# Another order of the setup and of the first two steps in a graph-convolution kernel

### What does this kernel compute?

```python
def hypergraph_conv(x, adj, W, b):
    H = (adj != 0).astype(x.dtype)
    w = adj.reshape(N, -1)[:, :C]            # first row of adj
    xw = jnp.einsum('ncd,hd->nch', x, W)
    Dn = jnp.einsum('nce,ne->nc', H, w);  Dn = jnp.where(Dn > 0, 1.0 / Dn, 0.0)
    Be = H.sum(axis=1);                   Be = jnp.where(Be > 0, 1.0 / Be, 0.0)
    m = Be[:, :, None] * jnp.einsum('nce,nch->neh', H, xw)
    return Dn[:, :, None] * jnp.einsum('nce,neh->nch', H, m) + b

u = layernorm(x)
h = layer_norm(relu(hypergraph_conv(u, adj, W1, b1)), gamma, beta)
x = x + u + hypergraph_conv(h, adj, W2, b2)
x = x + fp8_product(layernorm(x), ffn_weight)   # one scale from the amax of all graphs
```

### Which lines change?

No operation is added to or taken from the arithmetic. On the DMA queues, fetch_adj(1) goes from SyncE's queue to ScalarE's, behind u_high(0); ScalarE's queue waits for the first adj before it fetches gamma, beta, b2, b1 (now fourth) and the feed-forward weight. On GpSimd the beta product with W2 comes ahead of the statistics of graph 1. On ScalarE the sums over W2 come ahead of step 0. On VectorE the magnitudes of W1, b1 and the feed-forward weight are taken in different places, the statistics of graph 1 come before scale_w1, make_u(1) before make_mask(1), the magnitudes of W2 before the last make_h of step 0, scale_w2 after the first statistics tile of graph 2, and finish_w2 behind both z_low of step 1. On TensorE the transposes of W1 come first, and the maxima of W1 between the hi and lo edge sums; the maximum of the feed-forward weight goes with those of W2.

```diff
 (SyncE)
             transpose_mask(0)
-            fetch_adj(1)
             fetch_x(2)
 (GpSimd)
-            x_inverse_std(1)
             pool.wait_ge(beta_in, 16)
             nc.gpsimd.tensor_tensor(w2b, w2_raw, beta_row.unsqueeze(1).to_broadcast([PART, DT, F]), ALU.mult).then_inc(w2b_done, 1)
+            x_inverse_std(1)
 (ScalarE)
             act.dma_start(edge_rows[0:G, :], edge_w_dram).then_inc(edge_in, 16)
-            act.dma_start(b1_all[:, :], b1.partition_broadcast(PART)).then_inc(b1_in, 16)
+            act.wait_ge(adj_fetched, 16)
             act.dma_start(gamma_row, gamma.partition_broadcast(PART)).then_inc(gamma_in, 16)
             act.dma_start(beta_row, beta.partition_broadcast(PART)).then_inc(beta_in, 16)
             act.dma_start(b2_all[:, :], b2.partition_broadcast(PART)).then_inc(b2_in, 16)
+            act.dma_start(b1_all[:, :], b1.partition_broadcast(PART)).then_inc(b1_in, 16)
...
             u_high(0)
+            act.wait_ge(H_done, 1)
+            act.dma_start(adj_in, adj_dram[1]).then_inc(adj_fetched, 16)
...
-            def centre_w2():
+            def sum_w2():
                 act.wait_ge(w2g_done, 1)
                 for o in range(DT):
                     nc.scalar.activation(w2g[:, o, :], w2g[:, o, :], ACT.Copy, accum_out=w2_sum[:, o:o + 1]).then_inc(w2_sum_done, 1)
+
+            def centre_w2():
...
+            sum_w2()
 
             def step(n):
 (VectorE)
-            def row_magnitudes():
+            def w1_magnitude():
                 dve.wait_ge(w1_in, 16)
                 nc.vector.tensor_reduce(w_amax[:, 0:1], w1_raw, AX.XY, ALU.max, apply_absolute_value=True).then_inc(amax_rows, 1)
-                dve.wait_ge(ffn_in, 16)
-                nc.vector.tensor_reduce(w_amax[:, 3:4], ffn_raw, AX.X, ALU.max, apply_absolute_value=True).then_inc(amax_rows, 1)
+
+            def b1_magnitude():
                 dve.wait_ge(b1_in, 16)
...
             def w2_magnitudes():
                 dve.wait_ge(w2c_done, DT)
                 nc.vector.tensor_reduce(w_amax[:, 1:2], w2g, AX.XY, ALU.max, apply_absolute_value=True).then_inc(w2_amax_rows, 1)
+                dve.wait_ge(ffn_in, 16)
+                nc.vector.tensor_reduce(w_amax[:, 3:4], ffn_raw, AX.X, ALU.max, apply_absolute_value=True).then_inc(w2_amax_rows, 1)
...
             make_mask(0)
-            row_magnitudes()
             edge_weights()
+            w1_magnitude()
+            x_statistics(1)
             scale_w1()
-            x_statistics(1)
+            b1_magnitude()
 
             def step(n):
...
-                if n == 1:
-                    finish_w2()
                 if live(n - 2):
                     v_stats(n - 2, 0)
...
                 if live(n):
                     z_low(n, 1)
+                if n == 1:
+                    finish_w2()
                 if live(n - 1):
                     scale_xw(n, 0)
+                if n == 0:
+                    make_u(n + 1)
                 if live(n + 1):
                     make_mask(n + 1)
...
-                if live(n + 1):
+                if 0 < n < G - 1:
                     make_u(n + 1)
                 if live(n):
                     make_h(n, 1)
                     make_h(n, 2)
-                    make_h(n, 3)
                 if n == 0:
                     w2_magnitudes()
+                if live(n):
+                    make_h(n, 3)
                 for j in range(TILES):
...
+                    if n == 0 and j == 0:
+                        scale_w2()
...
-                if n == 0:
-                    scale_w2()
 (TensorE)
             def first_edge_sums():
+                transpose_w1()
                 pe.wait_ge(consts_done, 5)
                 pe.wait_ge(H_done, 1)
                 pe.wait_ge(u_hi_done, 1)
                 for j in range(TILES):
                     edge_sums(0, j, ("hi",), last=False)
-                transpose_w1()
+                first_maxima()
                 pe.wait_ge(u_lo_done, 1)
                 for j in range(TILES):
                     edge_sums(0, j, ("lo",))
-                first_maxima()
...
             def prepare_w2():
-                pe.wait_ge(w2_amax_rows, 2)
-                pe.wait_ge(a_done, 1)
+                pe.wait_ge(w2_amax_rows, 3)
+                pe.wait_ge(a_done, 2)
+                on_all_partitions(ffn_amax_early_bank[:, 0:PART], w_amax[:, 3:4])
                 on_all_partitions(w2_amax_bank[:, 0:PART], w_amax[:, 1:2])
```

More of the change, by code:

```diff
@@ L181, in adjacency_gnn_then_fp8_ffn @@
         bias_bank = bank[1][:, 2 * PART:4 * PART]
+        ffn_amax_early_bank = bank[2]
         vT_banks = [psum[:, 4 + 2 * p:6 + 2 * p, :] for p in range(2)]
@@ L707, in scale_w1 @@
                 link(nc.vector.tensor_reduce(w_amax_all[:, 0:1], amax_bank[:, 0:PART], AX.X, ALU.max))
-                link(nc.vector.tensor_reduce(w_amax_all[:, 3:4], amax_bank[:, PART:2 * PART], AX.X, ALU.max))
                 link(nc.vector.tensor_scalar(w_safe[:, 0:1], w_amax_all[:, 0:1], WEIGHT_FLOOR, None, ALU.max))
@@ L730, in scale_w2 @@
                 link(nc.vector.tensor_reduce(w_amax_all[:, 1:2], w2_amax_bank[:, 0:2 * PART], AX.X, ALU.max))
+                link(nc.vector.tensor_reduce(w_amax_all[:, 3:4], ffn_amax_early_bank[:, 0:PART], AX.X, ALU.max))
                 link(nc.vector.tensor_scalar(w_safe[:, 1:2], w_amax_all[:, 1:2], WEIGHT_FLOOR, None, ALU.max))
@@ L890, in first_maxima @@
             def first_maxima():
-                pe.wait_ge(amax_rows, 2)
+                pe.wait_ge(amax_rows, 1)
                 pe.wait_ge(edge_copied, 1)
-                on_all_partitions(amax_bank[:, 0:PART], w_amax[:, 0:1])
-                on_all_partitions(amax_bank[:, PART:2 * PART], w_amax[:, 3:4]).then_inc(amax_T, 1)
+                on_all_partitions(amax_bank[:, 0:PART], w_amax[:, 0:1]).then_inc(amax_T, 1)
             def first_edge_sums():
+                transpose_w1()
                 pe.wait_ge(consts_done, 5)
```

### Where does the old version spend its time?

One profiled execution on the slowest core, in us unless ns is written; L12 is line 12 of the kernel. 1 busy time (PEld: TensorE's weight loads), 2 busy tenths in 40 slices (PEclk: granted clock), 3 DMA queues, 4 the chain that ended last, 5 costly groups with the idle time before them and its releaser, 6 DMA issues.

```text
span 516.1 us, 9900 instructions
## 1 busy us (share of the span) xinstructions
PE 453.2 (88%) x3485; PEld 329.4 (64%) x3485; DVE 406.8 (79%) x1106; ACT 297.5 (58%) x643; POOL 380.4 (74%) x381
## 2 busy tenths in 40 slices
PE   3578999999999999999999999999999996746663
PEld 2325676776766767676867777777777764634441
DVE  4787777879798888888888797978887763569995
ACT  1358475766665756565857676675848583143330
POOL 3469687877787878787878787878797753149994
PEclk9878999999999999999999999999999998869996
DMA  8728465654454546474656556373524211003444
GB/s 289 212 51 194 108 136 136 114 142 104 121 126 125 121 117 131 107 139 89 153 111 142 151 95 172 75 174 74 153 53 72 52 43 41 1 0 137 163 161 192
DMA packets 111553, 61.63 MB, mean 119 GB/s; under 512 B 103808, under 2 KB 104704, under 8 KB 109456
## 3 DMA queue, kind: packets, MB, share of 16 engines
q1 hardware_dynamic: 110624, 59.79, 46.9%
q10 hardware_dynamic: 880, 1.21, 0.8%
HBM read 27.43 MB, written 8.39 MB: 69 GB/s over the span
## 4 chain that ended last, share of the span: by engine, by line
PE 64%; DVE 21%; ACT 6%; issue 4%; DMA 3%; POOL 1%; ACTq 0%; POOLq 0%; SPq 0%; DVEq 0%
PE banks L878 7%; PE banks L930 6%; PE banks L947 6%; PE banks L948 6%; PE banks L949 6%; PE banks L931 5%; PE banks L955 4%; PE banks L956 4%; PE banks L957 4%; PE banks L965 4%; PE banks L966 4%; PE banks L978 3%; PE banks L977 3%; DVE x L859 3%; DVE r_parts L854 3%
## 5 line engine op out<-in xcount | busy, mean ns | idle before, releaser
L362 POOL TENSOR_TENSOR r_parts<-h,r_parts 128x512 f16<-128x512 f32 x64 | 75.7, 1185 | 26.8 <-ACT r_parts L452 24.9
L437 ACT ACTIVATE v<-x,rows 128x256 f32<-128x256 f32 x64 | 34.7, 591 | 67.9 <-POOL rows L354 67.9
L947 PE MATMUL banks<-w_hi,rT_hi 128*128 128x256 f16 x256 | 70.5, 276 | 3.0 <-DMA rT_lo<-r_parts 3.0
L948 PE MATMUL banks<-w_lo,rT_hi 128*128 128x256 f16 x256 | 70.6, 276 | 0.0
L949 PE MATMUL banks<-w_hi,rT_lo 128*128 128x256 f16 x256 | 70.5, 275 | 0.0
L358 POOL TENSOR_TENSOR rT_lo<-rT_hi,rT_lo 128x512 f16<-128x512 f32 x32 | 37.4, 1167 | 37.4 <-ACT rT_lo L442 37.4
L965 PE MATMUL banks<-rT_lo,H 128*128 128x256 f16 x256 | 58.5, 278 | 2.3 <-POOL rT_lo L358 2.3
L878 PE MATMUL banks<-u_hi,H 128*128 128x257 f16 x256 | 58.0, 285 | 2.2 <-DVE H L599 2.2
L966 PE MATMUL banks<-rT_lo,H 128*128 128x256 f16 x256 | 58.4, 277 | 0.0
L930 PE MATMUL banks<-HT,m_hi 128*128 128x512 f16 x128 | 50.4, 394 | 8.0 <-DVE m_lo L609 7.6
L424 ACT ACTIVATE m_hi<-banks,rows 128x256 f16<-128x256 f32 x64 | 28.9, 472 | 48.7 <-DVE rows L605 48.7
(11 more groups left out here) (159 smaller groups left out, 1219.3 us busy)
## 6 DMA issues: line engine op xcount, KB each, us to landing
v<-in_adj_dram SPq DMA_DIRECT2D x16, 1024.0 KB, 5.9
x<-in_x_dram SPq DMA_DIRECT2D x16, 512.0 KB, 6.5
out_dram<-x SPq DMA_DIRECT2D x16, 512.0 KB, 2.6
v<-in_L_gnn_W_dram SPq DMA_DIRECT2D x2, 512.0 KB, 11.7
rT_hi<-r_parts SPq DMA_TRANSPOSE x64, 3.1
rT_lo<-r_parts SPq DMA_TRANSPOSE x64, 2.4
b_all<-in_L_gnn_b_dram ACTq DMA_DIRECT2D x1, 256.0 KB, 6.7
v<-in_L_gnn_gamma_dram ACTq DMA_DIRECT2D x1, 256.0 KB, 7.6
```

The lines of the kernel that those rows point to most:

```text
L362: nc.gpsimd.tensor_tensor(r_lo[:, t, :], h[:, t, :], r_hi[:, t, :], ALU.subtract).then_inc(r_lo_done, 1)
L947: nc.tensor.matmul(dst, rT_hi[:, t, k, :], w2_hi[:, k, :], start=(k == 0), stop=False)
L948: nc.tensor.matmul(dst, rT_hi[:, t, k, :], w2_lo[:, k, :], start=False, stop=False)
```

### How fast was the old version?

| | |
|---|---|
| median of 3 runs | 519.0 us |
| the profiled execution | 517.88 us, span 516.1 us |
| TensorE busy | 453.2 us (88%) |
| VectorE busy | 406.8 us (79%) |
| GpSimd busy | 380.4 us (74%) |
| ScalarE busy | 297.5 us (58%) |
| TensorE busy from 0 to 50 us, by tens | 1.09, 8.39, 6.38, 7.15, 7.71 us |
| TensorE busy from 50 to 100 us, by tens | 9.98, 10.00, 10.00, 10.00, 10.00 us |
| chain that ended last | TensorE 64%, VectorE 21%, ScalarE 6%, DMA 3%, GpSimd 1% |

### What was predicted before the run?

It took TensorE, busy without gaps in steady steps, as the bound, so idle time in the first two steps moves the end. Gains of 6.5 us less 4.2 us lost, net about 2 us: 519.0 becomes 517.0 us, range 514.0 to 520.8.

### Faster or slower?

Change in run time: -1.1%.

| | kernel before | changed kernel |
|---|---|---|
| median of 4 (lowest to highest) | 518.9 us (517.71 to 520.44) | 513.4 us (512.78 to 513.94) |
| ratio of the times, 95% interval | | 0.9892 [0.9862, 0.9922] |
| span of the profiled execution | 516.1 us | 511.0 us |
| measured again later, beside its variants | 518.24 us | 516.86 us (514.97 to 518.01), 0.9966 [0.9946, 0.9986] |

The change makes the kernel faster, by 5.5 us (1.1%) in the first measurement and by 1.4 us (0.3%) in the second; neither interval reaches 1. The difference between the two is part of what had to be explained.

A forecast was written before the change was run, and what follows sets the result against it.

The forecast's parts named there:

- The first wait, 3 us off: TensorE idle 3.89 us before graph 0's node sums: VectorE no longer waits 2.35 us for the ffn weight; about 3 us off.
- The second and third waits, 1.5 and 0.5 us off: TensorE idle 2.85 us before graph 0's product with W1, 2.29 us before W2 maxima: 1.5 and 0.5 us off.
- The clock, 1.5 us back: Matmuls last 0.58 us after the 2.85 us gap, later 0.38; shorter gaps give back about 1.5 us.
- the 2.85 us wait: TensorE's idle time before graph 0's product with W1, before the change.
- The new wait on w2_lo, 4.2 us lost: After graph 1's node sums, finish_w2 behind both z_low: about 2.6 us wait plus 1.6 us slow matmuls, together 4.2 us.
- the 2.3 us of the forecast's sum: Over the first two steps: gains of 6.5 us against a loss of 4.2 us, net given as about 2 us.
- The strongest way to the other side: GpSimd's W2 products overlap scale_w1, late b1 holds VectorE before first m_lo: gains 2.5 us, time 520.7 us; slower 0.24.

### Why was the forecast off: the clock, and waits it did not have?

The change makes the kernel faster because TensorE's waits in the first two steps get shorter and because its clock then stays high, which is worth nearly as much: TensorE starts the edge sums of graph 1 at 35.86 us instead of 44.55, and of these 8.7 us 3.45 go with the clock (1.27, 1.68 and 0.50 us in the three stretches before them) and the other 5.2 us come from the shorter waits; the edge sums themselves give 1.06 us of clock more. Step 1 then loses 6.5 us again, of which 2.65 us are the wait for w2_lo. The forecast was 517.0 us; the time was 513.4 us, and 516.86 us when it was measured again.

- **The first wait, 3 us off.** The size held: the node sums of graph 0 started 3.19 us earlier. The forecast's main reason was that VectorE no longer waits for the feed-forward weight. Moving its magnitude alone gave 518.35 us and node sums at 23.47 us instead of 23.62, so that reason is too narrow. The new lists without the new queues took 515.94 us, with node sums at 22.01 us; the new queues without the lists took 518.58 us. The lists carry the gain; which of their moves does it was not tried one by one.
- **The second and third waits, 1.5 and 0.5 us off.** They fell by 1.35 and 0.70 us. The forecast's ground for the second was that w1_lo, the low part of W1, meets less of GpSimd's work. That does not hold: it still took 3.49 us beside GpSimd, in both kernels, and was only earlier.
- **The clock, 1.5 us back: the step that failed.** The forecast priced one slow phase, the one behind the 2.85 us wait. Four stretches were slow, with a mean granted clock of 0.54 to 0.76 of 2.4 GHz, so partly at the lower level of 1.2; after the change three of them ran at 1.00, and together they took 4.5 us less. That the clock alone brings time was shown without taking any work away: filling TensorE's idle stretches of the old kernel with useless matmuls took it from 518.24 to 515.74 us. The 4.5 us themselves are read from the two profiles.
- **The new wait on w2_lo, 4.2 us lost.** It held: 2.65 us of wait and 1.50 us of slow matmuls behind it. Putting finish_w2 back ahead of z_lo took 515.51 to 512.96 us; moving it late in the old kernel cost 5.5 us. That slow matmuls follow this wait is not the rule, though: in a second profile of the changed kernel through_w2 ran at full clock behind 2.68 us, and the node sums ahead of the wait were slow (5.34 us instead of 4.26).
- **Not in the forecast: 2.4 us lost, 1.66 us gained.** The node sums of graph 1 now wait 1.61 us for ScalarE, which makes w2_hi ahead of m_hi; with their slower course this cost 2.4 us, nearly as much as the clock gave beyond its 1.5 us. So at the end of step 1 the lead was 3.23 us, not far from the 2.3 us of the forecast's sum. In the profiled pair the last step then ran 1.66 us faster, at full clock instead of 0.76, and this carried the lead to 5.04 us. That stretch follows the same 2.98 us wait in both kernels and was slow again (0.79) in the second profile of the changed kernel; which clock an execution gets there stays open, and it made the first difference look larger.
- **The strongest way to the other side** was that GpSimd's products would hold up scale_w1 and b1 would come late. Neither happened: the operations on one element a partition took 0.15 us beside GpSimd's product, and b1 was there.

The forecast also had no term for HT. Once m_lo is early, the DMA transpose of H ends last. It was issued at the same time as the fetch of adj(1), at 9.95 us, and came at 20.0 us in the first profile, at 22.3 us in the second, whose measurement gave 516.86 us, and at 22.7 us with finish_w2 put back. With adj(1) behind the transpose the wait for it was gone. Why the same program got HT 2.25 us later in the second profile than in the first stays open. That the second measurement lies next to 517.0 us is luck: the late HT is no part of the forecast.

### What carries over to other kernels?

Before pricing a shorter wait, read the granted clock of the stretch behind it, for every wait that changes: the clock gave 4.5 us here, the waits 5.2. When an order of lists is changed, ask for each moved operation which engine needs its result first (w2_lo here cost 2.65 us and the clock behind it) and which transfer becomes the last to arrive. Move long GpSimd operations only to places where VectorE has no short casts on the path: the order that kept them apart took 510.79 us, the one that let them meet 515.97 us (0.9844 and 0.9952 of the kernel before in the same measurements).

### What did the runs show of the hardware that was not expected?

- A cast of 64 elements a partition on VectorE took 2.02 to 2.37 us instead of 0.24 us beside GpSimd's elementwise operations, while tensor_scalar on one element a partition took 0.15 us beside them. The Trainium skill, "SBUF — State Buffer", section "Who interferes with whom", says that casts and tensor_scalar, where they run in a two-port mode, and GpSimd block each other for a whole instruction, and that tensor_tensor with both inputs in SBUF contends with GpSimd's reads. The trace agrees for the casts and for a tensor_tensor of 2.37 us, each of which ended just behind a GpSimd operation.
- After the same wait (2.65 and 2.68 us) in two profiles of one program, TensorE issued its next matmuls, about 15, 0.21 us apart in one and 0.11 in the other, where the slow ones came ahead of the wait. The Trainium skill, "TensorE: Matmul & The Clock Gate", section "What's actually happening", says of a kernel's start that the number of slow matmuls varies between runs of one kernel. The trace shows the same in the middle of one.
- The issue of the transpose of H held SyncE's queue for 7.54 us in the first profile of the changed kernel and 8.87 us in the second. Over all profiles it was 5.40 to 7.28 us where adj(1) came behind it and 7.54 to 9.86 us where the other queue fetched adj(1) at the same time; in the changed kernel the issue for the next graph took 1.32 us.
